# Landmark attention with an iterated inverse: two products in one step, a new program head, 16-bit transposes and new step tables

### What does this kernel compute?

```python
def _moore_penrose_pinv(x, num_iters):
    I = jnp.eye(x.shape[-1], dtype=x.dtype)
    V = x
    for _ in range(num_iters):
        KV = x @ V
        V = 0.25 * V @ (13.0 * I - KV @ (15.0 * I - KV @ (7.0 * I - KV)))
    return V

# attention: b 8, n 2048, d 512, 16 heads of 32, 64 landmarks, 6 turns
qkv = hidden_states @ Wqkv + bqkv
q, k, v = heads of qkv; q = q * scale
q_l, k_l = means of q, k over groups of 32 tokens
attn1 = softmax(q @ k_l^T); attn2 = softmax(q_l @ k_l^T); attn3 = softmax(q_l @ k^T)
out = attn1 @ (_moore_penrose_pinv(attn2, 6) @ (attn3 @ v))
x = layernorm(x + out @ Wout + bout)
# second half: the product of 8-bit integers
lhs_scale, rhs_scale = absmax of each row of x, of each column of rhs, / 127
q_lhs, q_rhs = round(x / lhs_scale), round(rhs / rhs_scale)
x = layernorm(x + (q_lhs @ q_rhs) * lhs_scale * rhs_scale)
```

### Which lines change?

- Of each turn of the inverse, the steps AT (the transposed product) and AN (the product itself) become one step A. Its first product goes to PIB and is read by ScalarE, the second goes to a bank of the ring and is read by VectorE. A batch has 25 steps of the inverse in place of 31.
- The program head is new: the key weights are loaded first, then the tokens of the first batch, then the other weights. The splitting of the weights and the quantization of the right-hand matrix stand between and behind the first keys, and of the eight low parts of the tokens VectorE makes two and GpSimd six.
- The rounded rows are kept as integers around 0x4300 in the low 16 bits of each word; TU transposes those 16 bits as bfloat16, and QZ reads them back as int16.
- The step tables of all engines are others, and the next batch's first tokens are asked for ahead of the residual rows.

```diff
+MIDDLE = 0x4300
 DUOS = N // 256
-
-PINV = ["KT"] + ["AT", "AN", "C", "E", "V"] * ITERS
-PINV_ACT = [sum(w in ("KT", "AT", "V") for w in PINV[:k]) for k in range(len(PINV) + 1)]
-PINV_DVE = [k - a for k, a in enumerate(PINV_ACT)]
+HEAD = None
+
+PINV = ["KT"] + ["A", "C", "E", "V"] * ITERS
+PINV_ACT = [sum(w in ("KT", "A", "V") for w in PINV[:k]) for k in range(len(PINV) + 1)]
+PINV_DVE = [sum(w in ("A", "C", "E") for w in PINV[:k]) for k in range(len(PINV) + 1)]
...
@@ PE_STEPS
-TR0.1.1 MFIN SI1.0 SI1.1 AT0.0 AT0.1 Q2.0 PJ0.0 PJ0.1 Q2.1 TR1.0.0 TR1.0.1 TR1.1.0 TR1.1.1 SI2.0 TU0.0 TU0.1
-SI2.1 AT1.0 AT1.1 FF0.0 FF0.1 PJ1.0 PJ1.1 TR2.0.0 Q3.0 Q3.1 TR2.0.1 TR2.1.0 TR2.1.1 TU1.0 SI3.0 TU1.1 SI3.1
...
+PINV22 Q1.0 PINV23 YT7 Q1.1 PINV24 TR0.0.0 TR0.0.1 TR0.1.0 TR0.1.1 MFIN SI1.0 SI1.1 AT0.0 AT0.1 Q2.0 Q2.1 PJ0.0
+PJ0.1 TR1.0.0 TR1.0.1 TR1.1.0 TR1.1.1 SI2.0 TU0.0 SI2.1 FF0.0 TU0.1 AT1.0 AT1.1 FF0.1 Q3.0 PJ1.0 PJ1.1 TR2.0.0
...
-RING = [s for s in PE_STEPS if s[0] in ("K", "V", "ET", "YT", "AT", "TU") or s[0] == "TR" and s[2] == 0]
+RING = [s for s in PE_STEPS if s[0] in ("K", "V", "ET", "YT", "AT", "TU") or s[0] == "TR" and s[2] == 0
+        or s[0] == "PINV" and PINV[s[1]] == "A"]
...
-            RAWW = sb("RAWW", [P, KC, 3 * D], F32, start)
-            RAWO = sb("RAWO", [P, KC, D], F32, start)
+            sb("OVER_KT_VHL", [P, 32 * 256], F32, start)
             RAWR = sb("RAWR", [P, KC, D], F32, start)
+            WOH = sb("WOH", [P, KC, D], F32R, start)
+            with ExitStack() as raw:
+                WORAW = sb("WORAW", [P, KC, D], F32, raw)
+            WOL = sb("WOL", [P, KC, D], F32R, start)
+            sb("OVER_ETB", [P, 4 * 256], F32, start)
+            QRHS0 = sb("QRHS0", [P, KC, D], BF16, start)
             RAMAX = sb("RAMAX", [P, D], F32, start)
-            RALL = sb("RALL", [P, D], F32, start)
-            RINV = sb("RINV", [P, D], F32, start)
-            QRHS0 = sb("QRHS0", [P, KC, D], BF16, start)
             RSC0 = sb("RSC0", [P, D], F32, start)
+            RINV = RAMAX
...
-            sp.dma_start(RAWW[:], wqkv.rearrange("(c p) n -> p c n", p=P)).then_inc(raw_in, 16)
-            sp.dma_start(RAWO[:], wout.rearrange("(c p) n -> p c n", p=P)).then_inc(raw_in, 16)
-            sp.dma_start(RAWR[:], rhs.rearrange("(c p) n -> p c n", p=P)).then_inc(raw_in, 16)
-            sp.dma_start(BIAS[:], bqkv[0:2 * D].rearrange("(t p) -> p t", p=P), allow_slow_non_contiguous=True
-                         ).then_inc(raw_in, 16)
-            for h in range(2):
-                sp.dma_start(VBIAS[64 * h:64 * h + 64], bqkv[2 * D:3 * D].rearrange(
-                    "(a p h d) -> h a p d", a=1, h=2, d=DH)[h].to_broadcast([64, PAIRS, DH])).then_inc(raw_in, 16)
-
-            for n, (dram, count) in enumerate(((wo_d, 1), (wv_d, 4))):
-                sp.wait_ge(w_hi, count)
-                sp.dma_start(dram[0], WSH[:].bitcast(F32)).then_inc(w_kept, 16)
-                sp.wait_ge(w_lo, count)
-                sp.dma_start(dram[1], WSL[:].bitcast(F32)).then_inc(w_kept, 16)
-            sp.wait_ge(start_done, 1)
-            sp.dma_start(q_d, QRHS0[:]).then_inc(w_kept, 16)
-            sp.dma_start(rsc_d, RSC0[:]).then_inc(w_kept, 16)
-            sp.wait_ge(w_kept, 96)
...
+            def part(n):
+                return wqkv.rearrange("(c p) n -> p c n", p=P)[:, :, n * D:(n + 1) * D]
+
+            sp.dma_start(WKRAW[:], part(1)).then_inc(wk_in, 16)
+            load_x(0, 0)
+            load_x(0, 1)
+            sp.wait_ge(wk_in, 16)
+            for d in range(2, 6):
                 load_x(0, d)
-            load_value_weights()
+            sp.wait_ge(x_loaded[2], 16)
+            load_x(0, 6)
+            load_x(0, 7)
+            sp.dma_start(WVRAW[:], part(2)).then_inc(wv_in, 16)
+            sp.wait_ge(x_loaded[6], 16)
+            sp.dma_start(RAWR[:], rhs.rearrange("(c p) n -> p c n", p=P)).then_inc(rhs_in, 16)
+            sp.dma_start(WQRAW[:], part(0)).then_inc(wq_in, 16)
+            sp.wait_ge(rhs_in, 16)
+            sp.dma_start(WORAW[:], wout.rearrange("(c p) n -> p c n", p=P)).then_inc(wo_in, 16)
+
+            sp.wait_ge(wo_lo, 1)
+            sp.dma_start(wo_d[0], WOH[:].bitcast(F32)).then_inc(wo_kept, 16)
+            sp.dma_start(wo_d[1], WOL[:].bitcast(F32)).then_inc(wo_kept, 16)
+            sp.wait_ge(r_done, 1)
+            sp.dma_start(q_d, QRHS0[:]).then_inc(rhs_kept, 16)
+            sp.dma_start(rsc_d, RSC0[:]).then_inc(rhs_kept, 16)
+            sp.wait_ge(w_loaded, 32)
+            sp.dma_start(wv_d[0], WSH[:].bitcast(F32)).then_inc(wv_kept, 16)
+            sp.dma_start(wv_d[1], WSL[:].bitcast(F32)).then_inc(wv_kept, 16)
+            sp.wait_ge(wo_kept, 32)
+            sp.wait_ge(rhs_kept, 32)
+            sp.wait_ge(wv_kept, 32)
...
+            for d in (0, 2, 4, 5, 6):
                 x_low(0, d)
+            x_low(0, 7, 3)
+            pool.wait_ge(r_max, 1)
+            nc.gpsimd.partition_all_reduce(RSC0[:], RAMAX[:], P, RMAX).then_inc(r_all, 1)
+            pool.wait_ge(r_inv, 1)
+            for c in range(KC):
+                nc.gpsimd.tensor_tensor(RAWR[:, c, :], RAWR[:, c, :], RINV[:], ALU.mult).then_inc(r_scaled, 1)
+            pool.wait_ge(r_scaled, KC)
+            nc.gpsimd.tensor_scalar(RAWR[:], RAWR[:], MAGIC, None, ALU.add).then_inc(r_whole, 1)
+            pool.wait_ge(r_whole, 1)
+            nc.gpsimd.tensor_scalar(QRHS0[:], RAWR[:], -MAGIC, None, ALU.add).then_inc(r_done, 1)
...
-            pe.wait_ge(start_done, 1)
             pe.wait_ge(const_done, CONSTANTS)
+            pe.wait_ge(wk_lo, 1)
...
                         k, what = st[1], PINV[st[1]]
+                        w = None
                         if what == "KT":
                             pe.wait_ge(kn_done, b + 1)
 
                         pe.wait_ge(pinv_act, b * PINV_ACT[-1] + PINV_ACT[k])
                         pe.wait_ge(pinv_dve, b * PINV_DVE[-1] + PINV_DVE[k])
-                        left, right = {"KT": (KN, None), "AT": (KN, VTI), "AN": (VTI, KN), "C": (ATI, T1),
-                                       "E": (ATI, T2), "V": (T1, VTI)}[what]
+                        if what == "A":
+                            w = bank_free(b, st, last)
                         settle_pe()
-                        for p in range(PAIRS):
-                            for h in range(2):
-                                r = slice(64 * h, 64 * h + 64)
-                                mm = nc.tensor.matmul(PIB[r, p * LM:(p + 1) * LM], left[r, p, :],
-                                                      EYE[r, :] if right is None else right[r, p, :],
-                                                      start=True, stop=True)
-                        mm.then_inc(pinv_ready, 1)
+                        for left, right, dst in {"KT": [(KN, None, PIB)], "A": [(KN, VTI, PIB), (VTI, KN, w)],
+                                                 "C": [(ATI, T1, PIB)], "E": [(ATI, T2, PIB)],
+                                                 "V": [(T1, VTI, PIB)]}[what]:
+                            for p in range(PAIRS):
+                                for h in range(2):
+                                    r = slice(64 * h, 64 * h + 64)
+                                    mm = nc.tensor.matmul(dst[r, p * LM:(p + 1) * LM], left[r, p, :],
+                                                          EYE[r, :] if right is None else right[r, p, :],
+                                                          start=True, stop=True)
+                            mm.then_inc(pinv_ready if dst is PIB else pinv_other, 1)
...
-                            mm = nc.tensor.transpose(w[:, c * P:(c + 1) * P], YB[:, s, c * P:(c + 1) * P], IDENT[:])
+                            low = YB[:, s, c * P:(c + 1) * P].bitcast(BF16).rearrange("p (k two) -> p k two", two=2)[:, :, 0]
+                            mm = nc.tensor.transpose(w[:, c * 64:(c + 1) * 64].bitcast(BF16), low, IDENT16[:])
...
+            def round_weights(loaded, dst, raw, done, n):
+                act.wait_ge(loaded, 16)
+                nc.scalar.copy(dst[:], raw[:]).then_inc(done, n)
+
+            def first_keys(c):
+                k_high(0, 0, c, WORK[WORK_BANK["K", 0, c]])
+
+            round_weights(wk_in, WKH, WKRAW, wk_hi, 1)
+            for d in range(6):
+                x_hi(0, d)
+            act.wait_ge(bias_in, 16)
+            first_keys(0)
+            x_hi(0, 6)
+            x_hi(0, 7)
+            first_keys(1)
+            round_weights(wv_in, WSH, WVRAW, w_loaded, 16)
+            first_keys(2)
+            round_weights(wq_in, WQH, WQRAW, wq_hi, 1)
+            first_keys(3)
+            round_weights(wo_in, WOH, WORAW, wo_hi, 1)
+            act.wait_ge(const_done, CONSTANTS)
...
+                        src = PIB
+                        if what == "A":
+                            src = w
+                            dve.wait_ge(pinv_other, b * ITERS + k // 4 + 1)
+                        else:
```

(133 more changed lines are left out.)

123 lines of the change are left out of this document (42 added, 81 removed).

### What does the profiler show before the change?

How to read it: one execution, slowest core, us unless ns; L and a number is a source line. 1 busy time by engine, 2 the same in 40 slices (tenths; PEclk the granted TensorE clock), 3 DMA queues, 4 the chain that set the end, 5 groups by cost and what they waited for, 6 DMA issues and landing times.

```text
span 3131.4 us, 68715 instructions
## 1 busy us (share of the span) xinstructions
PE 2931.9 (94%) x25793; PEld 2597.1 (83%) x25856; DVE 2220.3 (71%) x4205; ACT 1653.5 (53%) x2957; POOL 1165.9 (37%) x1644
## 2 busy tenths in 40 slices
PE   2999989999899998999989999999999999899997
PEld 2888878988789887898878887889878898788885
DVE  5558866588665886568865698556885579855786
ACT  2444665456644565445654456544565446644455
POOL 3003770047600575005840158301682026800276
PEclk9999999999999999999999999999999999999998
DMA  5001220022200221011210112101221021200111
GB/s 213 1 29 55 75 76 2 29 68 62 76 2 29 75 75 56 2 55 56 67 56 2 62 58 68 46 1 62 65 65 42 2 75 63 64 32 22 34 48 48
DMA packets 83635, 157.83 MB, mean 50 GB/s; under 512 B 8256, under 2 KB 41024, under 8 KB 78656
## 3 DMA queue, kind: packets, MB, share of 16 engines
q1 hardware_dynamic: 83264, 152.99, 14.5%
HBM read 114.43 MB, written 38.54 MB: 49 GB/s over the span
## 4 chain that ended last, share of the span: by engine, by line
PE 67%; issue 10%; POOL 9%; ACT 5%; DVE 5%; DMA 3%; SPq 1%; POOLq 0%; ACTq 0%; DVEq 0%
PE WORK L490 8%; PE WORK L492 8%; PE WORK L491 8%; PE EB L628 8%; PE EB L607 4%; PE WORK L596 4%; PE SBANK L490 3%; PE EB L490 3%; PE SBANK L491 3%; PE SBANK L492 3%; PE EB L492 2%; PE SBANK L587 2%; PE EB L491 2%; PE EB L711 2%; PE SBANK L588 2%
## 5 line engine op out<-in xcount | busy, mean ns | idle before, releaser
L304 POOL TENSOR_TENSOR TINY<-HALF 128x1 f32<-128x1 f32 x8 | 1.5, 193 | 1298.9 <-PE SBANK L588 1298.9
L467 POOL TENSOR_TENSOR PR<-PR,SM 128x1024 f32<-128x1024 f32 x128 | 242.6, 1906 | 286.4 <-DVE SM L1070 286.4
L946 DVE SCALAR_TENSOR_TENSOR KT<-WORK,BIAS,KT 64x512 fp32r<-64x512 f32 x256 | 192.0, 750 | 151.1 <-ACT KT L755 148.0
L490 PE MATMUL WORK<-WSH,XH 128*128 128x256 f32 x1024 | 293.2, 286 | 6.1 <-issue 6.0
L490 PE MATMUL SBANK<-XH,WQH 128*128 128x256 f32 x1024 | 295.0, 288 | 0.0
L1029 DVE TENSOR_TENSOR ETB<-WORK,ETB 128x512 fp32r<-128x512 f32 x256 | 174.6, 690 | 167.4 <-ACT ETB L821 165.3
L491 PE MATMUL WORK<-WSL,XH 128*128 128x256 f32 x1024 | 289.8, 283 | 0.0
L492 PE MATMUL WORK<-WSH,XL 128*128 128x256 f32 x1024 | 289.8, 283 | 0.0
L492 PE MATMUL SBANK<-XH,WQL 128*128 128x256 f32 x1024 | 289.5, 283 | 0.0
L491 PE MATMUL SBANK<-XL,WQH 128*128 128x256 f32 x1024 | 289.3, 283 | 0.0
L755 ACT ACTIVATE KT<-WORK,BIAS 64x512 fp32r<-64x512 f32 x256 | 174.9, 683 | 207.2 <-PE WORK L492 203.5
(11 more groups left out here) (174 smaller groups left out, 9294.2 us busy)
## 6 DMA issues: line engine op xcount, KB each, us to landing
XRAW<-in_turned_dram SPq DMA_DIRECT2D x64, 512.0 KB, 4.2
XR<-_attn_hidden_states_dram SPq DMA_DIRECT2D x128, 256.0 KB, 2.7
out_dram<-ZB SPq DMA_DIRECT2D x128, 256.0 KB, 2.1
WSH<-wv_split SPq DMA_DIRECT2D x8, 1024.0 KB, 5.2
WSL<-wv_split SPq DMA_DIRECT2D x8, 1024.0 KB, 7.2
WSH<-wo_split SPq DMA_DIRECT2D x8, 1024.0 KB, 4.9
WSL<-wo_split SPq DMA_DIRECT2D x8, 1024.0 KB, 7.0
QRHS<-q_kept SPq DMA_DIRECT2D x8, 512.0 KB, 5.3
```

What stands on the lines that cost most here:

```text
L467: nc.gpsimd.tensor_tensor(pr, pr, SM[:, s, :].rearrange("p (h a) -> p h a", a=1).to_broadcast([P, HEADS, LM]), ALU.mult).then_inc(b_norm, 1)
L490: nc.tensor.matmul(out_ap, lh, rh, start=start, stop=False)
L946: ins = nc.vector.scalar_tensor_tensor(KT[other, q, toks], w[r, :], BIAS[r, G + g:G + g + 1], KT[r, q, toks].bitcast(F32), ALU.add, sub)
```

### How fast was the old version?

| | |
|---|---|
| median of 3 runs | 3140.67 us (3138.86 to 3142.14) |
| the profiled execution's own time | 3133.37 us, span 3131.4 us |
| TensorE matmul (PE) busy | 2931.9 us, 94% |
| VectorE, ScalarE, GpSimd busy | 2220.3, 1653.5, 1165.9 us (71%, 53%, 37%) |
| mean granted TensorE clock | 0.986 |
| one turn of the batch loop in the middle, 445 to 828 us | 383 us, PE busy 364.76 us |
| 0 to 40 us | PE busy 0.00 us; the transfers moved 269 and 210 GB/s in its halves |
| 50 to 60 us | PE busy 4.80 us; 370 GB/s |

### Faster or slower?

Faster: a run takes 2.6% less time than it did.

The changed kernel takes 3056.14 us (median of 4 runs, 3051.62 to 3059.86) against 3139.77 us before: ratio 0.9738, 95% interval 0.9715 to 0.9762, so 84 us less. The forecast was 3056 us.

The account below looks back on a forecast made before the run. The prediction took the kernel as bound by TensorE, at work for 94% of the span. Its terms, 36 + 22 + 5 + 22 = 85 us off 3140.67 us, gave 3056 us, between 3025 and 3090 us.

Parts of the forecast that it names:

- the new program head: Start of the kernel: key weights and first tokens loaded first bring the first matmul forward; 36 us off.
- the 16-bit transposes: Transposes TU of the rounded rows: four take 0.22 us less, 28 us over 128 steps, some swallowed by waiting; 22 us off.
- the joint step of the inverse: In the inverse: 48 settling matmuls go, each at most 177 ns, and an occasional wait for a copy; 5 us off.
- the new step tables: Product FF now between a duo's two transposes TU gives the rounded rows more time; 22 us off.
- a wait for a copy now and then: In the inverse: occasional waits for a copy go too, counted within the 5 us with the settling matmuls.
- The danger named for the slow side: 48 more ring steps wait for VectorE; at 2.5 us each 120 us, about 3176 us; chance of slower 0.02.
- 6 of 28 us: At transposes TU: part of the 28 us saving is swallowed where the next TU waits for its rows, leaving 22 us.
- a quarter to a third of its 81.3 us: Share of the transposes TU's wait for the rounded rows that the new tables would remove: 22 us.
- one moved product: The first product FF, moved between the two transposes TU of a duo, giving the rounded rows more time; 22 us.
- 17 to 19 us: Program head: time of the first matmul, from the load time and the splitting of weights and tokens.
- as before: Program head: the last low part of the tokens still paces the first keys; part of the 36 us estimate.

Follow-up runs that it names:

- the new order of the second part alone: Kernel before with the new head and, from the first transposes TR on, the new step tables; inverse, 32-bit transposes and loads as before: 3105.98 us.

### Why was the prediction right in its total and wrong in its terms?

The time of 3056 us was met by luck: the errors of the terms cancelled. The forecast was 36 us off for the new program head, 22 us for the 16-bit transposes, 5 us for the joint step of the inverse and 22 us for the new step tables. The runs give about 23 us for the head, 2 to 3 us for the transposes (and 8 us on the wrong side in the old order), 9 us for the new order of the second part alone, and 47 us that came only with the joint step, the new order of the first part and the earlier loads put in together.

**The main cause.** The larger part of the gain comes from doing two products of each turn of the inverse in one step, in two PSUM banks, in an order of steps (and loads) that fits; neither gives it alone. Four kernels with the new head and 16-bit transposes show this. In the old order separate steps took 3122.8 us and the joint step 3194.3 us; in the new order separate steps took 3106.7 us and the joint step 3056.1 us. So the joint step costs 71 us in the old order and saves 51 us in the new one. The kernels with 32-bit transposes agree: the new head with the new order of the second part alone took 3106.0 us, and with the joint step and the rest of the new order 3058.7 us. Since the tables were not fitted anew to the separate steps, 51 us is what this taking apart costs, not a price of the joint step by itself.

**How it works.** Taken apart, the second product goes into the bank that ScalarE is still reading the first out of; in one step the products lie in two banks, ScalarE and VectorE read them side by side, and a batch has 25 rounds and not 31. By the traces three things make up most of the 51 us. First, entering and leaving a step costs TensorE time without any wait. The next product starts 0.107 us behind the settling matmul, the instruction ahead of it holds the engine about 0.09 us longer than it does elsewhere, and what follows the small products starts 0.148 us behind the last of them, against 0.05 us where the joint step goes over to its second product. For 48 steps that is some 14 us, an estimate from these start times. Second, the second product waits for the copy ATI of the first: 14 us in 16 waits, of which the profile lists 12.9 us. Third, the clock time not granted, (1 - mean granted clock) x span, is 18 us more over all runs (79 against 61 us). The Trainium skill, PSUM — Partial Sum Buffer, section "PSUM bank collisions raise a hardware error", says that two engines must not be in one bank and quadrant at once and that the bank has to be guarded by semaphores. The wait for ATI is such a guard, and the trace prices it: 12.9 us in 16 listed waits.

**What is not the joint step.** Against the kernel before, a wait of 12.3 us for the copy VTI is gone. It stood ahead of the product behind the last step of the inverse, once in each of seven batches, because ScalarE first waited for the next batch's tokens and cast them. It is gone with separate steps too, once they run under the new tables and loads. Behind it the clock fell too: with the new head and the new order of the second part alone, TensorE waited 8.8 us there, and in the 14 us or so of each batch behind that place 5.1 us of clock time in all were not granted, against none in the changed kernel. So a part of the 47 us is the place of one cast and one load. How large it is stays open, as no run changes these alone.

**The prediction sized the inverse by its removed instructions.** It counted 48 settling matmuls, and "a wait for a copy now and then", 5 us. The term was far too small: 48 entries and exits are some 14 us by the traces, and it had neither the waits for ATI nor the clock in it, nor that the new order pays only together with this step.

**The ring.** The danger named for the slow side, that 48 more users of two shared banks make TensorE wait for VectorE, is real: the joint step in the old order took 3194.3 us, with 28.0 us of waiting ahead of 24 joint steps and 12.1 us at the transposes YT, both for VectorE's reading of ET. That was slower than before the change by 1.9%.

**The 16-bit transposes.** Their price was forecast rightly: four take 0.22 us and not 0.44 us. What failed is the step from there to 22 us of time. With them in place of 32-bit ones in the changed kernel, TensorE was busy for 21.8 us less in the profiled executions and idle for 13.8 us more, and the medians differ by 2.5 us (3058.65 and 3056.14 us), within their spread. In the old order they made the kernel 8 us slower (3114.8 to 3122.8 us): idle time rose by 19.0 us against 14.5 us of work saved. TensorE is busy for 95% of the span, and yet it waits at these transposes for a chain of other engines (row statistics, scale, rounding on ScalarE) that does not get shorter; most of what is taken from its work there comes back as waiting. The rest goes to the clock: over all runs the clock time not granted was 61 us with 16-bit and 49 us with 32-bit transposes in the changed kernel, and 84 against 62 us in the old order. The prediction set only 6 of 28 us aside for the waiting and nothing for the clock.

**The tables.** The wait of the transposes for the rounded rows was to lose a quarter to a third of its 81.3 us. It went to 67.5 us, but 12.0 us of waiting for a bank came at the same place, and a wait for the scores that GpSimd normalizes added 8.5 us: no gain there. The new order of the second part alone gave 9 us of the forecast 22 us. The step that failed is reading a gain off one moved product without asking what the others then wait for.

**The head.** The first matmul came at 15.5 us, even before the forecast 17 to 19 us, and with the head alone the idle time fell by 34.8 us, near the forecast 36 us. Of that only 23 us reached the time. First, the stretch from the first matmul to the landmark product LM grew from 22.6 us (55.2 to 77.8) to 32.6 us (15.4 to 48.0), so the forecast's "as before" for the first keys failed. The last low part of the tokens came 17.4 us behind the first matmul and not 14.0 us: one low part took GpSimd 4.42 us in place of 2.4. From there to LM it took 15.2 us and not 8.6 us: the last product of keys ran at 1.2 GHz, and LM waited 4.0 us for VectorE's XSB, which now stands behind the splitting of weights and a reciprocal. Second, the busy time rose for the same matmuls. In the profiled executions it was 20.6 us, but the one of the kernel before was a quick one; over all runs the clock time not granted was 62 us in place of 50 us. The clock fell to 1.2 GHz behind idle stretches of TensorE (3.75 us ahead of 32.87 us, then 0.50 from 34 to 38 us). With matmuls on zeros put into those stretches it stayed at 2.4 GHz up to 65 us, which shows that the idle stretches caused the fall in the head. The Trainium skill, TensorE: Matmul & The Clock Gate, section "What's actually happening", says that a monitor sets the clock by how busy the engine has lately been; the trace agrees. But the time did not move (3056.3 us), since LM still waited for VectorE, and behind the next idle stretch, at 60 to 65 us, the clock fell in both kernels. Why the loop behind the new head, the same as before, also ran at a lower mean clock is not settled. Of the 22 us more in the two profiled executions 3.4 us lie ahead of LM and 11.9 us in the 10 us or so of each batch behind the last step of the inverse; no run isolates the reason.

### What carries over to other kernels?

Price a step by its round trip (what it costs to enter and to leave it, the guard of the bank, the copy, the next product) and not by its instructions. Taking two uses of one bank apart into two banks, read by two engines, was worth several times the instructions that it saved, but only in an order that leaves the second bank free in time: the same step was worth 51 us in one order and cost 71 us in another. Before a sum of gaps is called waiting, take off the gap that stands there when nothing waits: of 76.8 us ahead of the settling matmuls 13.0 us were waits. An engine at 95% busy is not the limit at every place; where it waits for a chain of others, halving its own work there bought 2.5 us of a forecast 22 us. When a forecast of several terms comes out right, run the parts: here the total was met with three of four terms wrong by more than half.

### What did the runs show of the hardware that was not expected?

The busy time of TensorE is no measure of work: with the same 25793 matmul records it was 2931.9 us before and 2952.5 us with the new head, at mean granted clocks of 0.986 and 0.979. A gain in work or waiting was paid back in part by the clock. The table has medians over all runs, in us; the last column is each run's time less its clock time not granted, (1 - clock) x span.

| kernel | time | not granted | the rest |
|---|---|---|---|
| before | 3139.8 | 50 | 3087 |
| new head | 3114.8 | 62 | 3054 |
| new head, 16-bit transposes | 3122.8 | 84 | 3040 |
| new head, new order of the second part | 3106.0 | 67 | 3039 |
| changed, with 32-bit transposes | 3058.7 | 49 | 3008 |
| changed | 3056.1 | 61 | 2994 |
| changed, joint step taken apart | 3106.7 | 79 | 3027 |

Over the 21 runs of the kernel before, the time lies between 3127.6 and 3146.6 us and the last column between 3084 and 3092 us, so most of the spread between runs goes with the clock. In the last column the head gives 34 us (forecast 36) and the 16-bit transposes 14 us in either order (forecast 22). This is arithmetic and no experiment: only in the head does a run show that idle stretches made the clock fall.

The granted clock does not show every slow stretch. The first twelve matmuls of the keys start 0.43 us apart from 15.45 us on, the pace of 1.2 GHz, while the view has 1.00; with matmuls on zeros ahead of them they start 0.23 us apart.
